# An attention and expert kernel on one core: five steps moved between the last attention unit and the shared expert

## The chip, the cores and the metric

The kernel runs on one core of a Trainium2 chip. The metric is the device time of one execution in microseconds, taken as the median of several runs. The profile is one further execution, recorded by the hardware profiler, with a time of its own.

## What is computed

There are 2048 tokens of 256 numbers. Two layers follow each other; each normalises the tokens, scales and shifts them by a row from a small modulation product, and adds a gated result back. The change lies between the first layer's attention and its feed-forward part. Cut to what matters:

```python
h = layernorm(x) * (1 + ca) + sa
x = x + ga * (softmax(q @ k.T / 4) @ v + h)     # 16 heads of 16, all 2048 tokens
h = layernorm(x) * (1 + cb) + sb
logits = h @ router_w.T                          # 8 experts
top2 = top_k(softmax(logits), 2)                 # shares divided by their sum
moe = sum(share * (silu(h @ gate_w[e]) * (h @ up_w[e])) @ down_w[e] for e, share in top2)
shared = (silu(h @ s_gate_w + b) * (h @ s_up_w + b)) @ s_down_w + b   # 352 wide, every token
x = x + gb * (moe + shared)
```

The second layer (a small relu attention with the first 32 tokens, and a product with binarised weights) comes behind it and is not touched.

## The kernel before

Every engine runs a program of its own, in an order written out by hand; they meet by semaphores. The 2048 tokens are four chunks (0 to 3) of 512, 16 tiles of 128. Nothing reorders an engine's work at run time: whatever stands behind a waiting instruction waits too.

**Attention** is 16 units, one for each chunk of queries and group of four heads. A unit has 16 steps (t = 0 to 15), one for each tile of keys. In a step TensorE (PE) makes four score products (L687), ScalarE (ACT) four exponentials of them, the softmax (L1202, 128x512 each), and TensorE weighs the step before with the values (`weigh`, L721, or in halves, L728), collecting in bank 7 of PSUM. Four banks take the scores in the last unit, so TensorE can be at most about a step ahead of ScalarE. When a unit is done, VectorE (DVE) takes its output out (`leave_output`, L1443) and inverts the sums (`invert_sums`, L1447), GpSimd (POOL) scales and gates it (L2055, L2058), SyncE's queue (SP) moves it in 16 small DMAs (L409, `move_attention`) and GpSimd adds it to x (L2066, `att_s`).

**In the last unit** (NU - 1) the feed-forward part of chunks 0 to 2 already begins beside it, since their attention is complete. For each chunk c: VectorE takes statistics (`statistics(1, c)`, L1342 and L1347), GpSimd makes the inverse deviation (`deviation`, L1973 and L1975), VectorE normalises (`normalise`, L1362), TensorE turns the result in two halves (`turn1`, L782), VectorE scales each half and keeps a high part and a full copy (`both_halves`, `halves`, L1498 and L1501, `h_full_s`), GpSimd subtracts for the low part (`input_rest`, L2146, `h_lo_s`), and TensorE makes the router's logits of it (`logits`, L805). GpSimd also writes the chunk's rows for the routed experts (`tokens_by_row`, L2137 and L2139, 128x1024 each); the next chunk's normalisation waits for the first of the two, as both use one buffer. For the router VectorE subtracts the maximum (`router_logits`, L1515 to L1517, `lg_s`), ScalarE takes the exponential (`router_exp`, L1192, `exp_s`), VectorE ranks the experts (`router_ranks`, L1525 to L1535, `chosen_s`) and makes the shares (`shares`, L1545 to L1550). On ScalarE the exponentials of chunks 0 and 1 are put ahead of a step of the last unit by the table `exps`, of step number to chunk.

**The shared stage** has 12 rounds (n = 0 to 11), three for each chunk. In a round TensorE makes the gate product and the up product (`hidden`, L841, six passes each), ScalarE the silu (L1225), VectorE the gated product (L1669, `t_s`), ScalarE its high part (L1230) and VectorE its low part (L1673), and TensorE the down product of the round before (`down`, L862); the gate product of round n waits for the gated product of round n - 2. `beside_shared(n)` on TensorE and on VectorE puts other work into round n, by one order on each: the sort, the turning and scaling of chunk 3, the last logits in round 7, the ranks of chunk 3 in round 8. ScalarE and VectorE also round the expert weights there (L1212 and L1625). On TensorE the gate products of rounds 0 and 1 stand ahead of the loop, with the last step's value product between them; behind them are the logits of chunk 2.

**The sort** gives each token two slots in a list ordered by expert: 13 small matmuls (L874, L877) and 13 small VectorE instructions (L1562 to L1579), which end in `slot_s`. `sort(0)` covers chunks 0 to 2, `sort(1)` chunk 3. Behind `slot_s`, GpSimd scatters the rows to DRAM with two indirect DMAs for each tile of tokens (`place`, L2191): 24 for the first part, 8 for the second. Only one engine queue holds them, and between them stand the deviation and the residue of chunk 3. SP loads the first routed tiles when all 24 have landed (L519), and TensorE turns them in behind the last rounds (L910).

**The routed stage** takes 46 tiles of 128 slots, each with its expert's weights (L939 for gate and up, L953, L965), and the second layer follows. Its start is the first L939.

## Time and profile before

| what | us |
|---|---|
| median of 3 runs | 1035.29 |
| lowest and highest of them | 1034.99, 1039.31 |
| the profiled execution: its own time | 1034.94 |
| the profiled execution: its span | 1033.2 |
| last unit's softmax, steps 0 to 15 | 701 to 747 |
| shared stage, first gate product to last down product | 749 to 830 |
| routed tiles | 830 to 966 |

The span is what the profiler saw between the first and the last instruction; the execution's time has 1.7 us around it. In every row of a timeline the first number is the start in microseconds from the span's beginning, the second the duration; "x4" is the number of instructions merged into the row, and a bracket says how long the engine was idle before it and who released it. Granted clock 1.00 is TensorE's 2.4 GHz, 0.50 is 1.2 GHz.

### The profile page before, as it was taken

Reading aid. Unit: us, or ns where it says so; the run is one execution under the profiler, and the core shown is the slowest. Engines: PE = TensorE matmul, PEld = TensorE weight load, DVE = VectorE, ACT = ScalarE, POOL = GpSimd, SP = SyncE. Lnnn points to the kernel's source line nnn. Section 1 sums busy time; section 2 is a strip of 40 time slices with the busy share of each in tenths; the row PEclk is TensorE's granted clock in tenths of the full one; section 3 lists DMA queues with packets and bytes.
Section 4 is the critical chain, followed back from the end, with each engine's and each line's share of the span. In section 5 each row is a group of like instructions: output and inputs, shape, how many; then the busy total and the mean of one; then the engine's idle time right before and its main releaser. Section 6 shows DMA issues by size and latency. Waiting matters only on the chain. (4 is left out here: it accounts for less than half of the span.)

```text
span 1033.2 us, 19481 instructions
## 1 busy us (share of the span) xinstructions
PE 974.8 (94%) x7152; PEld 493.8 (48%) x7152; DVE 865.8 (84%) x1148; ACT 678.7 (66%) x1316; POOL 350.1 (34%) x362
## 2 busy tenths in 40 slices
PE   7999999999999999999999999999887979998857
PEld 5453333333333333333333333334366868887646
DVE  5588999999999999999999999984587554575786
ACT  2414777888888888888888888897634234443312
POOL 3286893120110502101201201058438530054553
PEclk8999999999999999999999999999889789998898
DMA  6799000151110110110110101200001135434211
GB/s 219 206 167 188 27 17 7 22 161 38 42 38 7 42 38 7 41 40 7 39 36 11 39 13 35 68 6 7 1 6 71 72 97 159 123 119 129 87 46 62
DMA packets 90131, 65.57 MB, mean 63 GB/s; under 512 B 48406, under 2 KB 77942, under 8 KB 89462
## 3 DMA queue, kind: packets, MB, share of 16 engines
q1 hardware_dynamic: 85334, 54.36, 21.2%
q0 software_dynamic: 3072, 8.39, 2.4%
q10 hardware_dynamic: 1632, 1.58, 0.4%
q8 instruction: 59, 0.97, 0.4%
q14 instruction: 34, 0.28, 0.1%
HBM read 34.93 MB, written 26.74 MB: 60 GB/s over the span
## 5 line engine op out<-in xcount | busy, mean ns | idle before, releaser
L1202 ACT ACTIVATE prob<-ps 128x512 f32<-128x512 f32 x1024 | 546.9, 598 | 99.5 <-PE ps L687 84.4
L1422 DVE TENSOR_REDUCE mxp<-ps 128x2 f32<-128x1024 f32 x480 | 579.5, 1222 | 12.2 <-PE ps L659 7.3
L687 PE MATMUL ps<-qst,kst 50*128 50x512 f32 x1024 | 368.8, 450 | 2.3 <-ACT prob L1202 2.3
L659 PE MATMUL ps<-kst,qst 48*128 48x512 f32 x960 | 332.3, 449 | 0.1
L687 PEld LDWEIGHTS ps<-qst,kst 50*128 50x128 f32 x1024 | 155.7, 186 | 233.3 <-ACT prob L1202 214.6
L728 PE MATMUL ps<-prob,vp 128*32 128x256 f32 x2832 | 226.2, 391 | 0.0
L659 PEld LDWEIGHTS ps<-kst,qst 48*128 48x128 f32 x960 | 131.5, 185 | 12.5 <-issue 6.5
L728 PEld LDWEIGHTS ps<-prob,vp 128*32 128x32 f32 x2832 | 55.7, 108 | 130.6 <-issue 70.1
L2053 POOL TENSOR_TENSOR rec<-o_x,neg 128x16 f32<-128x16 f32 x14 | 40.9, 2920 | 163.0 <-DVE o_x L1443 162.9
L1995 POOL CAST nmp<-nmx 128x16 fp32r<-128x16 f32 x16 | 3.2, 198 | 251.7 <-DVE nmx L1426 230.2
L721 PE MATMUL ps<-prob,vp 128*32 128x512 f32 x632 | 87.3, 625 | 0.0
L1687 DVE TENSOR_TENSOR hdt<-ps,sgt 128x176 f32<-128x176 f32 x46 | 15.6, 340 | 51.9 <-ACT sgt L1255 40.2
L1473 DVE TENSOR_REDUCE mxp<-ps 128x2 f32<-128x1024 f32 x32 | 39.3, 1227 | 15.1 <-PE ps L755 15.1
L1255 ACT ACTIVATE sgt<-ps 128x176 f32<-128x176 f32 x46 | 14.6, 318 | 51.1 <-PE ps L939 44.2
L2221 POOL DMA_INDIRECT yg<-y_slots,slots x32 | 33.0, 1030 | 25.2 <-DVE x L1755 17.2
L939 PE MATMUL ps<-gu_hi,th 128*128 x92 | 36.7, 399 | 1.7 <-ACT th L1248 0.9
L965 PE MATMUL ps<-d_hi,hh 88*128 x92 | 31.7, 345 | 5.2 <-ACT ysb L1268 2.1
L1362 DVE TENSOR_SCALAR xh<-x,mv,rs 128x256 f32<-128x256 f32 x56 | 24.8, 505 | 13.3 <-POOL rs L1975 6.0
L2209 POOL TENSOR_TENSOR x<-x,gsd 128x1024 f32<-128x1024 f32 x4 | 9.7, 2446 | 67.0 <-DVE gb L1716 67.0
L1268 ACT ACTIVATE ysb<-ps 128x256 f32<-128x256 f32 x46 | 17.7, 384 | 22.0 <-PE ps L965 16.5
L939 PE MATMUL ps<-gu_lo,th 128*128 x92 | 31.8, 346 | 0.0
L939 PE MATMUL ps<-gu_hi,tl 128*128 x92 | 31.6, 344 | 0.0
(264 smaller groups left out, 1275.2 us busy)
## 6 DMA issues: line engine op xcount, KB each, us to landing
qst<-q_parts SPq DMA_DIRECT2D x96, 64.0 KB, 2.6
xg<-x_slots SPq DMA_DIRECT2D x46, 128.0 KB
y_slots<-ysb SPq DMA_DIRECT2D x46, 128.0 KB
x_slots<-zero SPq DMA_DIRECT2D x10, 512.0 KB, 3.0
kst<-k_parts SPq DMA_DIRECT2D x18, 256.0 KB, 11.5
k_parts<-parts SPq DMA_DIRECT2D x8, 512.0 KB, 4.2
q_parts<-parts SPq DMA_DIRECT2D x8, 512.0 KB, 6.8
att_t<-att_u SPq DMA_DIRECT2D x256, 8.0 KB, 1.8
```

Of the source, the lines that this page charges most:

```text
L659: last = nc.tensor.matmul(ps[:, 2 * p + b, :], qst[rows, g, a, P * j:P * (j + 1)], kst[rows, GP * g + a, CH * m:CH * (m + 1)], start=True, ...
L687: nc.tensor.matmul(ps[:, score_bank(done), :], kst[rows, GP * g + k // 2, P * t:P * (t + 1)], qst[rows, g, k // 2, :], start=True, stop=Tr ...
L721: last = nc.tensor.matmul(ps[VW * k:VW * (k + 1), 7, :], vp[:, g, t, k, :], prob[:, t % 2, k, :], start=t == 0, stop=t == MT - 1)
L728: last = nc.tensor.matmul(ps[VW * k:VW * (k + 1), 7, cols], vp[:, g, t, k, :], prob[:, t % 2, k, cols], start=False, stop=False, skip_grou ...
L939: last = nc.tensor.matmul(ps[:, 2 + i % 2, 0:2 * I], a[:, i % 2, k, :], b[:].rearrange("p e k n i -> p (e k n i)")[:, bass.ds(e * GW + k * ...
L965: last = nc.tensor.matmul(ps[:, 6, 0:D], a[:, i % 2, n, :], b[:].rearrange("p e n d -> p (e n d)")[:, bass.ds(e * (2 * D) + n * D, D)], st ...
L1202: nc.scalar.activation(prob[:, t % 2, k, :], ps[:, score_bank(u * (G * MT) + G * t + k), :], ACT.Exp, scale=DH ** -0.5).then_inc(p_s, 1)
L1362: nc.vector.tensor_scalar(dst, x_cols(t), mean, rs, ALU.subtract, ALU.mult).then_inc(xh_s, 1)
L1422: nc.vector.tensor_reduce(own, ps[:, 2 * p:2 * p + 2, :], AX.X, ALU.max).then_inc(mx_read, 1)
L1473: nc.vector.tensor_reduce(own, ps[:, 2 * p:2 * p + 2, :], AX.X, ALU.max).then_inc(mx_read, 1)
L2053: nc.gpsimd.tensor_tensor(rec[:], o_x[:, :, DH], neg1[:], ALU.pow).then_inc(rec_s, 1)
L2221: nc.gpsimd.indirect_dma_start(yg[:, m % YG, :], None, y_slots[part], bass.IndirectOffsetOnAxis(ap=slots[:, TPC * d + j, k:k + 1], axis=0) ...
```

## The change

Five things are moved; no instruction is added or taken away.

- ScalarE: the router's exponential of chunk 0 goes from ahead of step 7 to ahead of step 10 of the last unit.
- TensorE: the last step's value product stands ahead of both first gate products of the shared stage, not between them.
- VectorE: the statistics of chunk 2 come before the ranks and shares of chunk 0; the last unit's output is taken out and its sums inverted before the ranks and shares of chunk 1, not behind them.
- TensorE and VectorE: the first sort goes from round 1 to round 2 of the shared stage, on VectorE ahead of the statistics of chunk 3, which were there.
- GpSimd: the residue of chunk 3 stands behind 8 scatters (tiles 0 to 3), not behind 14.

```diff
--- before.py
+++ after.py
@@ -879,17 +879,17 @@
                                             start=False, stop=t == tiles - 1, skip_group_check=True)
                 last.then_inc(sort_ps, 1)
 
+            pe.wait_ge(p_s, NU * G * MT)
+            weigh(NG - 1, MT - 1)
             pe.wait_ge(shared_s, 3)
             pe.wait_ge(tables_s, 3)
             pe.wait_ge(h_full_s, KT * (NC - 1))
             hidden((sg_hi, sg_lo), 0, 0).then_inc(g_ps, 1)
-            pe.wait_ge(p_s, NU * G * MT)
-            weigh(NG - 1, MT - 1)
             hidden((sg_hi, sg_lo), 0, 1).then_inc(g_ps, 1)
             logits(2, 5, 64)
 
             def beside_shared(n):
-                if n == 1:
+                if n == 2:
                     sort(0)
                 if n in (4, 5):
                     if n == 4:
@@ -1204,7 +1204,7 @@
 
             for u in range(NU - 1):
                 unit(u, u == 0)
-            unit(NU - 1, False, exps={7: 0, 15: 1})
+            unit(NU - 1, False, exps={10: 0, 15: 1})
 
             def gate_up_rounded(i):
 
@@ -1605,16 +1605,16 @@
             normalise(1, 1)
             router_logits(0, 2, 0)
             both_halves(1)
+            statistics(1, 2)
             router_ranks(0)
             shares(0)
-            statistics(1, 2)
             normalise(1, 2)
             router_logits(1, 2, 32)
             both_halves(2)
+            leave_output(NU - 1)
+            invert_sums(NU - 1)
             router_ranks(1)
             shares(1)
-            leave_output(NU - 1)
-            invert_sums(NU - 1)
             router(2, 5, 64)
 
             def gate_up_rest(i):
@@ -1638,10 +1638,9 @@
                     gate_up_rest(1)
 
             def beside_shared(n):
-                if n == 1:
+                if n == 2:
                     dve.wait_ge(pv_s, MT * (NU - 1))
                     sort(0)
-                if n == 2:
                     dve.wait_ge(att_s, NU)
                     statistics(1, NC - 1)
                 if n == 3:
@@ -2194,10 +2193,10 @@
 
             place(0, range(0, 1))
             deviation(1, NC - 1)
-            place(0, range(1, 7))
+            place(0, range(1, 4))
             pool.wait_ge(sc_ps, G * MT * NU)
             input_rest(NC - 1)
-            place(0, range(7, PARTS[0][1]))
+            place(0, range(4, PARTS[0][1]))
             pool.wait_ge(pv_s, MT * NU)
             tokens_by_row(NC - 1)
             place(1, range(PARTS[1][1]))
```

## Rows read from the trace of the kernel before

**Rows 1.** The page of the profile, part 1: busy time of each engine

```profile
PE 974.8 (94%) x7152; PEld 493.8 (48%) x7152; DVE 865.8 (84%) x1148; ACT 678.7 (66%) x1316; POOL 350.1 (34%) x362
```

**Rows 2.** Ten-microsecond windows: length, busy time by engine, granted clock, DMA share, GB/s

```profile
720.00:730.00 10.00, 8.47 (x32) 2.78 (x32) 5.33 (x9) 6.20 (x13) 3.96 (x4) 0.66 0.04 4
800.00:810.00 10.00, 10.00 (x42) 9.10 (x43) 0.65 (x4) 1.51 (x2) 7.67 (x8) 0.50 0.24 93
810.00:820.00 10.00, 10.00 (x54) 8.37 (x53) 6.82 (x12) 2.00 (x3) 7.07 (x4) 0.93 0.26 92
```

**Rows 3.** Timeline of ACT, last unit: start, duration, engine, line, operation, [idle before, releaser]

```profile
715.04 2.06 ACT L1202 ACTIVATE prob<-ps 128x512 f32<-128x512 f32 x4 [0.36 <-PE ps L687]
720.76 0.23 ACT L1192 ACTIVATE pr<-lg 128x32 f32<-128x32 f32 x1 [3.65 <-DVE lg L1517]
...
730.09 4.03 ACT L1202 ACTIVATE prob<-ps 128x512 f32<-128x512 f32 x8 [0.58 <-PE ps L687]
...
744.94 2.06 ACT L1202 ACTIVATE prob<-ps 128x512 f32<-128x512 f32 x4 [1.18 <-PE ps L687]
```

**Rows 4.** Timeline of DVE, last unit and shared stage

```profile
717.50 3.23 DVE L1517 TENSOR_TENSOR lg<-ce,r 128x32 f32<-128x32 f32 x1
...
721.37 0.79 DVE L1501 TENSOR_SCALAR h32a<-ps,mcol 128x512 f32<-128x512 f32 x1
...
752.95 2.60 DVE L1531 TENSOR_TENSOR cmp2A<-pr 128x256 f32<-128x256 f32 x1
755.59 0.43 DVE L1532 TENSOR_TENSOR cmp2A<-cmp2A,tri 128x256 f32<-128x256 f32 x1
...
763.72 0.75 DVE L1669 SCALAR_TENSOR_TENSOR hid<-ps,bu,sig 128x512 f32<-128x512 f32 x1
...
769.06 0.25 DVE L1562 SCALAR_TENSOR_TENSOR over<-ps,count 128x96 f32<-128x96 f32 x1
...
772.55 0.17 DVE L1579 TENSOR_SCALAR owner<-ends 1x31 int32<-1x31 f32 x1
...
777.42 0.75 DVE L1669 SCALAR_TENSOR_TENSOR hid<-ps,bu,sig 128x512 f32<-128x512 f32 x1 [0.17 <-ACT sig L1225]
...
788.75 0.81 DVE L1501 TENSOR_SCALAR h32b<-ps,mcol 128x512 f32<-128x512 f32 x1
...
819.94 0.75 DVE L1669 SCALAR_TENSOR_TENSOR hid<-ps,bu,sig 128x512 f32<-128x512 f32 x1
```

**Rows 5.** Timeline of PE, last unit and shared stage

```profile
716.94 0.73 PE L687 MATMUL ps<-qst,kst 50*128 50x512 f32 x4
...
721.53 2.25 PE L687 MATMUL ps<-qst,kst 50*128 50x512 f32 x4 [2.28 <-ACT prob L1202]
...
763.87 0.26 PE L874 MATMUL ps<-chosen,before_bf 128*128 128x96 bf16 x1 [3.43 <-DVE chosen L1535]
...
799.61 0.35 PE L805 MATMUL ps<-rw_hi,hT_hi 128*128 128x8 f32 x1 [4.26 <-issue]
...
830.48 0.42 PE L939 MATMUL ps<-gu_hi,th 128*128 x1 [0.33 <-ACT th L1248]
```

**Rows 6.** Timeline of POOL, last unit and shared stage

```profile
711.76 8.92 POOL L2129 TENSOR_TENSOR d_lo<-d_raw,d_hi 88x4096 fp32r<-88x4096 f32 x1 [0.88 <-DVE xh L1362]
...
752.82 2.45 POOL L2139 TENSOR_TENSOR h_tmA<-h_tmA,rows 128x1024 f32<-128x1024 f32 x1
...
774.47 0.93 POOL L2066 TENSOR_TENSOR x<-x,att_t 128x256 f32<-128x256 f32 x1 [13.22 <-DMA att_t<-att_u]
...
785.16 1.61 POOL L2191 DMA_INDIRECT x_slots<-h_tmA,slots  x1 [0.30 <-issue]
...
798.24 1.28 POOL L2146 TENSOR_TENSOR hT_lo<-h32b,hT_hi 128x512 fp32r<-128x512 f32 x1
...
811.37 0.96 POOL L2191 DMA_INDIRECT x_slots<-h_tmA,slots  x1 [0.30 <-issue]
```

**Rows 7.** Timeline of SP's queue: tile loads, merged

```profile
813.75 23.12 SPq L519 DMA_DIRECT2D xg<-x_slots  x8
```

## The prediction

> **What bounds the kernel now.** I read the page first. The span is 1033.2 us and TensorE is busy for 94% of it [rows 1], so time can only be won where TensorE waits, or where it runs at 1.2 instead of 2.4 GHz. The ten-microsecond windows of the stretch that the diff touches come next: the granted clock was 0.66 from 720 to 730, 0.50 from 800 to 810 and 0.93 from 810 to 820 [rows 2]. Last the timelines, engine by engine, for what the waits hang on. Four places cost time.
>
> - Step 7 of the last unit. The router's exponential stands ahead of step 7's softmax and waited 3.65 us for VectorE's subtraction [rows 3], which took 3.23 us and ended at 720.73 [rows 4], just behind GpSimd's 8.92 us residue of the down weights (711.76 to 720.68) [rows 6]. TensorE then sat idle for 2.28 us and ran its next four score products in 2.25 us instead of 0.73 [rows 5].
> - Step 15, whose softmax started at 744.94 after another wait, with the second exponential ahead of it [rows 3].
> - The step from attention to the shared stage: the first gated product came at 763.72 [rows 4], at the end of VectorE's router work; TensorE idled 3.43 us [rows 5].
> - The last token chunk's logits: TensorE waited 4.26 us, to 799.61 [rows 5]. The page calls this "issue", but POOL had ended the last residue at 799.52 [rows 6]: the residue stands behind 14 scatters, while its second input was there at 789.56 [rows 4]. The clock then stayed low [rows 2].
>
> The chain that ended last holds none of this stretch, as it is followed back only to 980 us; the first routed tile's first product, at 830.48 [rows 5], is my gauge, for everything behind it hangs on it by the same queues.
>
> **The change, part by part.** Savings are shifts of a named event against its own time in the profiled run.
>
> *Exponential at step 10, statistics of chunk 2 ahead of the ranks.* One step takes 2.42 us: 2.06 of softmax and 0.36 of waiting [rows 3]. Step 7 can start at 715.04 + 2.42 = 717.46. At step 8 TensorE has to turn the second half of chunk 1, and waits for VectorE's copy of the first half (721.37 + 0.79 = 722.2 [rows 4]), which does not move: about 1.3 us of idle time stay. I get step 9 at 723.3, the exponential at 725.4 without a wait and step 10 at 725.7 instead of 730.09 [rows 3]. Five steps of 2.42 us lead to 737.8. The statistics of chunk 2 come eight microseconds earlier, so POOL's two row operations on chunk 1 (2.4 us each, like the one of 2.45 [rows 6]) now fall beside the ranks of chunk 0. Such a meeting has a price in the trace: a VectorE comparison took 2.60 us beside POOL's operation, to 0.43 us for the next one [rows 4]. I charge both meetings, 4.3 us in all; the normalisation still ends at about 737.6, 0.5 us behind TensorE's need for it. The second exponential goes at 738.4 and step 15 at 738.7 against 744.94: **-6.2 us**.
>
> *Last value product first, output left ahead of ranks 1.* TensorE has weighed the last step by 741.9 and starts the shared stage at 742.3, when the last half is copied; the product moves into that wait and costs nothing. If the copy came earlier, it would cost its 1.1 us of queue. VectorE takes out the output (about 1 us) and enters the ranks at 743.1; GpSimd's residue and two row operations (to 748.6) hold it as before. Then 1.5 us of ranks, 1.8 of shares, 0.8 of logits, 0.3 of exponential and 2.9 of ranks of chunk 2 lead to 756.0 for the first gated product, against 763.72: -7.7, so **-1.5 us** for this part. The attention's 16 moves start on SP's queue behind GpSimd's gating at 750.0; with the 13.22 us that they took [rows 6] the sum is in x at 764, before the statistics of chunk 3 (770) and ScalarE's third rounding (766) want it.
>
> *First sort in round 2.* On TensorE it stood in an idle stretch and now costs 0.9 us of queue. On VectorE its 13 instructions take 3.7 us (769.06 to 772.72 [rows 4], the first and the last), now ahead of 1.8 us of statistics in one round. The fourth gated product is wanted at about 769.5 and comes at 772.0 instead of 777.42 [rows 4], -5.4: **+2.3 us**. The scatters start at 769.4 instead of 775.71 (the sum's 774.47 + 0.93 + 0.3 [rows 6]).
>
> *Last residue behind 8 scatters.* TensorE gets to the logits at 799.61 - 4.26 - 5.4 = 789.9. Eight scatters end 12.3 us after their start, at 781.7, the residue's first half at 783.0; its second waits for the copy at 784.2 (789.56 - 5.4) and ends at 785.5. So the 4.26 us go, and with them the low clock: 10 us at 0.50 and 1.4 us in the next window [rows 2] are 11.4 us at 1.2 GHz, half of which is 5.7; I take 5.4, as part of the rounds is not TensorE's: **-9.7 us**.
>
> *The tail.* Round 9's gated product stood at 819.94 [rows 4] behind ranks that met GpSimd's row operations; they are now clear of them, and I get 802.3, -17.6: **-2.5 us**. But the row operations of chunk 3, behind the last scatter (807.4 for 812.33 [rows 6]), now meet the low halves of the last rounds: one meeting of about 2.4 us comes back, **+2.3 us**.
>
> That is -6.2 - 1.5 + 2.3 - 9.7 - 2.5 + 2.3 = -15.3 us. One cost no row shows: TensorE will be idle for some 7 us (750 to 757), longer than anywhere here. Below, the low clock lasts no longer than before and it costs 0; above, as long as behind the 4.26 us wait, 11.4 us [rows 2], against some 5 before: (11.4 - 5)/2 = 3.2 us. The wait at step 8 may also pull the clock down, 0 to 2 us. The idle time of 2.28 us, which did so [rows 2, 5], is near the second, the 4.26 us nearest to the first; as VectorE paces part of these rounds I take 1.3 us of the 5.2. Net -14.0 us: 1034.94 - 14.0 = **1020.9 us**, made against the profiled execution's own time, which lies 0.35 us under the median of 1035.29. I do not correct for that.
>
> A scatter took 1.61 us beside VectorE's subtraction of gate weights, 0.96 us at its plainest [rows 6]. The Trainium skill (SBUF — State Buffer, "Who interferes with whom") says that two-operand VectorE work only blocks GpSimd's reads and infers that descriptor writing goes on; by that the scatters would end some 2 us earlier, at 805. The sum would not move, only the margin of the first rival.
>
> **The rivals.**
> *The scatters become the bound.* They keep their 36.6 us (775.71 to 812.33) plus 1.2 us of new idle time. The first tile load left 1.4 us behind the last scatter (813.75 [rows 7] to 812.33 [rows 6]); with some 2 us for the load, an estimate, the first tile is read in at 811, where TensorE wants it at 811: no margin. For it: that tie. Against: an earlier start would widen it. Scatters that start or run 3 us late give 1024.
> *The wait changes owner.* The logits' wait stays because the last copy slips behind sort, statistics and two weight subtractions, or the tail keeps to VectorE's total work. Only the first three terms are left, -5.4: 1029.5. Against: four microseconds of margin (785.5 to 789.9).
> *Slower: the clock stays down.* The place is the 7 us hole ahead of round 0, since sort and hidden products that used to break it have gone or run early. A microsecond at half clock costs half of one, so from 28 us at 1.2 GHz on the gain of 14 is gone; with 45 us of it, most of the rounds between 757 and 815, it is 1020.9 - 1.3 + 22.5 = 1042. For it: 10 us at 0.50 with TensorE busy throughout [rows 2]. Against: it recovered there while the same rounds ran. The Trainium skill (TensorE: Matmul & The Clock Gate, "HAM oscillation — how this bites in real kernels") says that waits inside a loop can throttle the clock anew in each turn; by that rule this rival would hold for as long as rounds wait for VectorE, and the trace agrees only in that short waits of 2.28 us were followed by a low clock.
> *The change does not do what it says.* If each order is only swapped against an equal wait: 1035.
>
> **How the numbers follow.** Forecast 0.68 (its own range 1016 to 1024), scatters 0.12, changed owner 0.10, slower 0.05, nothing 0.05. A measurement of this kernel tells about 0.5% or 5.2 us from nothing, so faster is below 1030.1. The forecast, the scatters and six in ten of the changed owner's cases are faster: 0.86. The rest of it and "nothing" are the same: 0.09. Slower: 0.05. The low end takes the clock's cost at 0 and no meeting in the tail, 1034.94 - 15.3 - 2.3 = 1017.3, and a little for a step 8 without its idle time (1.3): 1016. The high end reaches past the scatters' case and the clock's upper bound to 1028.
>
> **What would show it.** In the changed kernel: no exponential of the router with over 0.5 us of wait in the last unit; step 15 near 739; the first gated product near 756 behind some 7 us of idle TensorE; the fourth near 772; no wait ahead of the last logits, at about 790, and a granted clock near 1 from 795 to 810; the first routed tile near 815. It is wrong if that last event lies after 822, if a window behind 765 shows half clock for over 10 us, or if the tiles wait for their loads.

## The result and the profile after

The changed kernel took 1032.16 us in the median of 19 runs (1028.01 to 1035.57), the kernel before 1036.05 us beside it (19 runs, 1033.45 to 1042.47): a ratio of 0.9958, 95% interval 0.9946 to 0.997. It is faster by 4 us where 14 were forecast. The whole interval is below 1, but the gain is below the 0.5% that I had set as the least that can be told, and the time lies outside the range of 1016 to 1028.

The page of the changed kernel, its busy times; the one profiled execution took 1034.53 us, its span is 1032.7 us. It answers to [rows 1]:

```profile
PE 969.0 (94%) x7152; PEld 492.2 (48%) x7152; DVE 862.9 (84%) x1148; ACT 678.9 (66%) x1316; POOL 350.9 (34%) x362
```

TensorE is busy for 5.8 us less in about the same span: less of its work ran at the low clock, and the time came back as idle time. The ten-microsecond windows say where, with the columns of [rows 2]:

```profile
720.00:730.00 10.00, 8.95 (x58) 3.31 (x56) 9.07 (x19) 8.34 (x18) 7.47 (x7) 1.00 0.07 8
800.00:810.00 10.00, 3.64 (x16) 2.29 (x14) 0.58 (x3) 2.19 (x3) 7.56 (x9) 0.87 0.26 105
810.00:820.00 10.00, 6.13 (x24) 5.15 (x24) 6.69 (x13) 2.08 (x4) 4.86 (x3) 0.62 0.21 66
```

From 720 to 730 the granted clock is 1.00 where it was 0.66. From 800 to 810 TensorE is busy for 3.64 us out of 10; before it was busy for all ten, at 0.50. From 810 to 820 it is busy for 6.13 us, at 0.62. One hole has been filled and another is there. ScalarE's timeline, to be held against [rows 3] (step 15 was at 744.94):

```profile
740.33 2.06 ACT L1202 ACTIVATE prob<-ps 128x512 f32<-128x512 f32 x4
...
801.02 0.23 ACT L1192 ACTIVATE pr<-lg 128x32 f32<-128x32 f32 x1 [5.45 <-DVE lg L1517]
801.27 1.28 ACT L1225 ACT_TABLE_LOAD   x1
805.96 0.68 ACT L1225 ACTIVATE sig<-ps,bg 96x512 f32<-96x512 f32 x1 [3.40 <-remote]
```

The column in brackets is the idle time before an instruction and what ended it; "remote" means that the semaphore it waited for was raised just before, but that no instruction had ended shortly before to raise it. Step 15 came at 740.33. The sigmoid of round 8, at 805.96, is the new thing: it came 3.40 us behind a table load that had ended at 802.55. VectorE, against [rows 4] (first gated product 763.72, fourth 777.42, round 9's 819.94):

```profile
758.03 0.75 DVE L1668 SCALAR_TENSOR_TENSOR hid<-ps,bu,sig 128x512 f32<-128x512 f32 x1
...
772.99 0.72 DVE L1668 SCALAR_TENSOR_TENSOR hid<-ps,bu,sig 128x512 f32<-128x512 f32 x1
...
792.86 0.75 DVE L1668 SCALAR_TENSOR_TENSOR hid<-ps,bu,sig 128x512 f32<-128x512 f32 x1
...
800.35 0.19 DVE L1515 TENSOR_REDUCE r<-ps 128x4 f32<-128x32 f32 x1 [5.35 <-remote]
...
812.37 0.75 DVE L1668 SCALAR_TENSOR_TENSOR hid<-ps,bu,sig 96x512 f32<-96x512 f32 x1 [11.38 <-remote]
...
818.34 0.75 DVE L1668 SCALAR_TENSOR_TENSOR hid<-ps,bu,sig 128x512 f32<-128x512 f32 x1
```

The reduction at 800.35 is the first instruction that reads the last chunk's logits, and waited 5.35 us; round 8's gated product waited 11.38 us, to 812.37. What they need is seen on TensorE, against [rows 5] (logits of the last chunk 799.61, first routed tile 830.48):

```profile
795.85 0.25 PE L805 MATMUL ps<-rw_hi,hT_lo 128*128 128x8 f32 x1
...
797.17 0.40 PE L841 MATMUL ps<-hT_hi,sg_lo 128*96 128x512 f32 x1
...
798.56 0.39 PE L841 MATMUL ps<-hT_hi,su_lo 128*96 128x512 f32 x1
...
803.81 0.39 PE L841 MATMUL ps<-hT_lo,su_hi 128*128 128x512 f32 x1 [0.94 <-issue]
...
813.84 1.22 PE L862 MATMUL ps<-sd_hi,hid_hi 96*128 96x256 f32 x4 [8.94 <-ACT hid_hi L1230]
...
828.88 0.42 PE L939 MATMUL ps<-gu_hi,th 128*128 x1 [0.32 <-ACT th L1248]
```

The last product of the logits started at 795.85 and took 0.25 us: VectorE's reduction came 4.25 us behind its end. The third and fourth rows are the ends of round 8's gate and up products (sg and su). The trace also records when each semaphore is raised, and these times name what was late:

| TensorE's work | ended | its semaphore was raised | who started then |
|---|---|---|---|
| last logits | 796.10 | 800.26 | VectorE's reduction, 800.35 |
| gate product, round 8 | 797.56 | 805.93 | ScalarE's sigmoid, 805.96 |
| up product, round 8 | 798.95 | 812.28 | VectorE's gated product, 812.37 |
| gate product, round 9 | 801.79 | 813.18 | ScalarE's sigmoid, 813.69 (busy until then) |
| up product, round 9 | 804.90 | 813.26 | VectorE's gated product, 818.34 (busy until then) |

ScalarE's own word was prompt: its sigmoid ended at 806.64 (805.96 + 0.68), and its semaphore was raised at 806.65. The gated product needs the up product too, and it was that release which came 13.3 us behind the recorded end. So everything that is late here is a release of TensorE's. TensorE's ends are modelled, so whether its products or only their release came late is not told; it did stop within a product of round 9 that waits for nothing in the program (0.94 us, the row at 803.81). It then stood idle for 8.94 us. On GpSimd, against [rows 6], this is what ran meanwhile, and behind it SP's first tile load, against [rows 7]:

```profile
787.40 2.62 POOL L2145 TENSOR_TENSOR hT_lo<-h32b,hT_hi 128x512 fp32r<-128x512 f32 x1 [1.36 <-DVE h32b L1501]
790.18 0.99 POOL L2190 DMA_INDIRECT x_slots<-h_tmA,slots  x1 [0.16 <-issue]
...
799.07 0.96 POOL L2190 DMA_INDIRECT x_slots<-h_tmA,slots  x1 [0.30 <-issue]
...
809.18 0.96 POOL L2190 DMA_INDIRECT x_slots<-h_tmA,slots  x1 [0.30 <-issue]
```
```profile
812.35 1.78 SPq L519 DMA_DIRECT2D xg<-x_slots  x4
```

The residue stands at 787.40, and behind it 16 scatters run in a row, from 790.18 to 810.14, each 0.96 us behind a gap of 0.30 (the first 0.99 behind 0.16). SP's first tile load, at 812.35, waits for the scatters and for round 8's up product. The last record of a landing is at 811.54, so it was the same late release, at 812.28, that let both SP and VectorE go.

### The profile page after: what moved, and what is told of

Read it like the earlier page. It is cut to its first block and busy times, and to the rows that moved or that the text cites. A ratio compares the mean times of both kernels' runs of the same rounds, so it can differ in the third digit from the quotient of the medians.

```text
span 1032.7 us, 19482 instructions
## 1 busy us (share of the span) xinstructions
PE 969.0 (94%) x7152; PEld 492.2 (48%) x7152; DVE 862.9 (84%) x1148; ACT 678.9 (66%) x1316; POOL 350.9 (34%) x362
## 5 line engine op out<-in xcount | busy, mean ns | idle before, releaser
L2220 POOL DMA_INDIRECT yg<-y_slots,slots x32 | 32.9, 1029 | 25.1 <-DVE x L1754 15.6
L1362 DVE TENSOR_SCALAR xh<-x,mv,rs 128x256 f32<-128x256 f32 x56 | 22.6, 465 | 9.6 <-POOL rs L1974 6.4
## 6 DMA issues: line engine op xcount, KB each, us to landing
kst<-k_parts SPq DMA_DIRECT2D x18, 256.0 KB, 11.4
```

The lines of the kernel that those rows point to most:

```text
L1362: nc.vector.tensor_scalar(dst, x_cols(t), mean, rs, ALU.subtract, ALU.mult).then_inc(xh_s, 1)
L2220: nc.gpsimd.indirect_dma_start(yg[:, m % YG, :], None, y_slots[part], bass.IndirectOffsetOnAxis(ap=slots[:, TPC * d + j, k:k + 1], axis=0) ...
```

## The experiments

All of them start from the changed kernel unless told otherwise. Theory: a long unbroken series of scatters on GpSimd holds up what the other engines wait for. Rivals: code or the table load at that place of the program; one odd execution; a price of the new order itself.

**The changed kernel again, unedited.**

> The changed kernel once more, unedited. If the long waits of round 8 belong to the schedule, VectorE is again idle for over 8 us before round 8's gated product (it was 11.4 us) and the first routed tile starts near 829; the ratio to the kernel before is 0.994 to 0.998. If they were an accident of the one profiled execution, VectorE waits under 3 us there, and the first tile starts near 817, the unprofiled times staying where they are.

1028.74 us (1022.68 to 1035.92, 10 runs), ratio 0.9925 (0.989 to 0.9961). The reduction waited 5.13 us and round 8's gated product 7.86 us, so the stall is no accident of one execution, though both the wait and the ratio lie just outside what I had written. TensorE's up product of round 8 ended at 798.40 and was released at 807.89. Single executions lie 13 us apart.

**Without the 16 scatters behind the residue** (their rows are never written; the tile loads wait for the first eight).

```
-            place(0, range(4, PARTS[0][1]))
```

> The changed kernel with the 16 scatters behind the last residue left out (part of the rows of the routed experts is missing; 8 scatters of the first part stay, and the tile loads wait for those). Scatter theory (the run of scatters on GpSimd holds the other engines up): the waits without a reason in the program go, VectorE sees the last logits within 0.3 us of their end (it took 4.3), round 8's gated product follows within 3 us of them, and the first routed tile starts at 812 to 817. Code theory (VectorE's next block of instructions is late at this place of its program, whatever runs beside it): VectorE still stops for 4 us or more at one of the two places, and the first tile starts after 820.

1018.29 us. VectorE's reduction and gated product, and TensorE's first routed tile:

```profile
796.55 0.18 DVE L1515 TENSOR_REDUCE r<-ps 128x4 f32<-128x32 f32 x1
...
799.48 0.75 DVE L1668 SCALAR_TENSOR_TENSOR hid<-ps,bu,sig 96x512 f32<-96x512 f32 x1 [2.29 <-ACT sig L1225]
```
```profile
815.00 0.42 PE L939 MATMUL ps<-gu_hi,th 128*128 x1 [0.33 <-ACT th L1248]
```

No wait at the reduction (VectorE was busy until then, so the row alone would not show a short delay; in the record no release up to the first tile is over 0.3 us late), 2.29 us for the sigmoid at the gated product, and a first routed tile at 815.00, which is where the prediction had it. The chain that I worked out comes out at its end when the scatters are away. It is one execution, and its time also lacks the scatters' own cost, so this is a bound and no price.

**Code moved:** 64 one-column memsets of an unused tile at the start of VectorE's program.

```
+            for i in range(64):
+                nc.vector.memset(padt[:, i:i + 1], 0.0)
```

> The changed kernel with 64 one-column memsets of an unused tile at the start of VectorE's program, which shift all of its code by 64 instructions and cost nothing there, as VectorE waits for x. Scatter theory: nothing changes, VectorE again waits 8 us or more ahead of round 8's gated product, ratio to the kernel before 0.994 to 0.998. Code theory: the stop moves 64 instructions earlier, to rounds 3 to 5, or goes; if it goes, the first tile starts near 816 and the ratio is 0.983 to 0.988.

1034.62 us, ratio 0.9999 (0.9968 to 1.003), and the stall at the same two instructions (waits of 5.03 and 7.83 us). The ratio is outside the 0.994 to 0.998 that I had expected, but a stall that came from where VectorE's code lies should have moved with it, so this rival fell. The semaphores say the same: in the changed kernel the reduction, the sigmoid and the gated product each started within 0.1 us of its semaphore being raised. The whole trace lies about 5.5 us later as early as step 15 (745.85 for 740.33). The edit also adds a tile and so moves buffers; which of the two costs this was not told apart.

**The residue behind 14 scatters again**, all other parts of the change kept.

```
-            place(0, range(1, 4))
+            place(0, range(1, 7))
             ...
-            place(0, range(4, PARTS[0][1]))
+            place(0, range(7, PARTS[0][1]))
```

> The changed kernel with the last residue behind 14 scatters again, the other four parts kept. My sum: the logits' wait comes back, TensorE waits to about 796, the first routed tile starts 9.7 us later than it would with all parts, if nothing else held it. If the stop of round 8 ends only with the last scatter (about 812), the residue's place is worth little: the first tile starts within 3 us of the changed kernel's 828.9, ratio 0.994 to 0.999. If the residue's place made the stop, there is none here and the first tile starts near 824.

1030.38 us (1029.57 to 1032.17, 10 runs), ratio 0.9958 (0.9944 to 0.9972): what the whole change had in the first comparison, and within the interval of 0.989 to 0.9961 that it had beside this run. TensorE's logits, VectorE's reduction and product:

```profile
795.51 0.34 PE L805 MATMUL ps<-rw_hi,hT_hi 128*128 128x8 f32 x1 [5.53 <-issue]
```
```profile
803.43 0.19 DVE L1515 TENSOR_REDUCE r<-ps 128x4 f32<-128x32 f32 x1 [10.60 <-PE ps L805]
...
807.73 0.75 DVE L1668 SCALAR_TENSOR_TENSOR hid<-ps,bu,sig 96x512 f32<-96x512 f32 x1 [3.66 <-PE ps L841]
```

TensorE waits 5.53 us for the residue, and its products end late at the low clock (the last logits at 803.3). But the reduction follows them at once, and so does the gated product: no stall, though ten scatters run beside it (795.58 to 807.97). The early residue, my largest term, is worth 0.3% in the changed kernel by this pair, which is within the noise.

**The two row operations of chunk 3 in the middle of the 16 scatters.**

```
-            place(0, range(4, PARTS[0][1]))
+            place(0, range(4, 8))
             pool.wait_ge(pv_s, MT * NU)
             tokens_by_row(NC - 1)
+            place(0, range(8, PARTS[0][1]))
```

> The changed kernel with GpSimd's two row operations of chunk 3 (2.36 us each) in the middle of the run of 16 scatters: 8 scatters, the row operations, 8 scatters. If a long unbroken run of scatters holds up what the other engines wait for (my theory), the wait ahead of the last logits' subtraction is at most what it was (to 800), the router's sigmoid and round 8's gated product follow at once (gated product near 803 to 804 instead of 812.4), the last scatter moves to about 814, and the first routed tile comes near 820: about 1022 to 1025. If the stall has to do with something else at that place of the program (code, the table load), it stays: first routed tile at 828 or later, 1030 or more. If any 8 scatters in a row bring it, it comes back at rounds 9 to 10 in the second half and the time lies between.

1027.19 us (4 runs), ratio 0.9899 (0.985 to 0.9947), above the 1022 to 1025 that I had for this theory. The reduction is still 4.3 us late (801.89), but round 8's product is at 806.32, 4.4 us behind it instead of 12.0. A break in the series is worth something. Now the tile loads start at 819.77 and hold the first tile to 824.91.

**Half of the 16 scatters left out** (the last 8; their rows are never written).

> The changed kernel without the last 8 of its 24 scatters (the routed tiles then read rows that no scatter has written). If the stall lasts as long as scatters are being written or landing, it ends near 800: the subtraction at 800 as before, no wait ahead of the sigmoid, round 8's gated product near 803, first routed tile near 818, 1021 to 1023. If it is set off by the first scatters behind the residue and lasts some 15 us by itself, the gated product stays near 812 and the time near 1030. If only the last 8 matter, the subtraction too is at once, at 796.5, and the time is that without any of the 16, 1018.

1018.41 us, one execution. The logits' release came 2.55 us behind their end, the reduction at 794.95 and the gated product at 798.48; I had expected 800 and 803. This is nearly the time without any of the 16. The last of the 8 scatters ended at 796.26 and the last late release came at 797.94; in the changed kernel the 16 ended at 810.14 and the last came at 813.26. The stall reaches little further than the scatters do.

**The kernel before with the early residue and nothing else.**

```
-            place(0, range(1, 7))
+            place(0, range(1, 4))
             ...
-            place(0, range(7, PARTS[0][1]))
+            place(0, range(4, PARTS[0][1]))
```

> The kernel before, with the last residue behind 8 scatters instead of 14 and nothing else changed. By the prediction's term alone it would gain the 4.26 us wait and its low clock, 9 us: 1026. By the theory of the long run it meets the same stall (16 scatters in a row from about 791, logits ending at 799.4, in the same place of the run) and gains nothing: 1033 to 1037. If the stall needs the other parts of the change, it gains 5 to 9 us.

1035.31 us, ratio 0.9996 (0.997 to 1.0021). VectorE:

```profile
803.43 0.19 DVE L1515 TENSOR_REDUCE r<-ps 128x4 f32<-128x32 f32 x1 [5.31 <-remote]
...
815.41 0.75 DVE L1669 SCALAR_TENSOR_TENSOR hid<-ps,bu,sig 96x512 f32<-96x512 f32 x1 [11.33 <-remote]
```

It is the same pair of waits as in the changed kernel, 5.31 and 11.33 us. The stall comes with the residue's place, not with the other parts, and it eats all that the place was to bring.

**Waits for landed scatters inside the series**, behind 4, 8 and 12 of the 16, and behind 4 of the last run of 8 (part B):

```
                 for t in tiles:
+                    if (part, t) in ((0, 6), (0, 8), (0, 10), (1, 2)):
+                        pool.wait_ge(placed[part], 16 * 2 * t)
```

> The changed kernel in which GpSimd waits, behind every four scatters of the run of 16 (and once in the last run of 8), until all scatters so far have landed. If what the other engines wait for is held up by scatters that pile up unlanded, the first of these waits is long (over 4 us) and the stalls go: the subtraction of the last logits near 797, round 8's gated product near 800 to 802. If the writing of the scatters holds the others up and each lands within some 2 us, the stalls shrink to what is left of a group of four (1 to 3 us each), the last scatter lands near 818 and the first routed tile comes at 822 to 825, bound by its load: 1024 to 1028. If neither matters, the gated product stays at 812 and the first tile goes past 830.

1023.84 us (1022.86 to 1026.99, 4 runs), ratio 0.9876 (0.9845 to 0.9907). GpSimd around the first of the waits, then VectorE, then TensorE at the first tile's input:

```profile
792.98 0.96 POOL L2192 DMA_INDIRECT x_slots<-h_tmA,slots  x1 [0.30 <-issue]
795.61 0.96 POOL L2192 DMA_INDIRECT x_slots<-h_tmA,slots  x1 [1.67 <-DMA x_slots<-h_tmA,slots]
```
```profile
795.46 0.19 DVE L1515 TENSOR_REDUCE r<-ps 128x4 f32<-128x32 f32 x1 [1.31 <-PE ps L805]
...
798.39 0.75 DVE L1668 SCALAR_TENSOR_TENSOR hid<-ps,bu,sig 96x512 f32<-96x512 f32 x1 [2.29 <-ACT sig L1225]
```
```profile
818.71 0.66 PE L910 MATMUL ps<-ident,xg 128*128 128x128 f32 x2 [6.42 <-DMA xg<-x_slots]
```

The reduction came 0.1 us behind the last logits (795.10 + 0.25) and the gated product 2.3 us behind the subtraction. The stall is gone. The gap with each wait in it was 1.67 us, however many scatters stood before it, so the scatters do not pile up unlanded. TensorE now waits 6.42 us for the first tile's load, since the last scatter ends at 815.2: the first rival's mechanism, the scatters as the bound.

**The row operations behind the first four of the 16**, 12 scatters in a row behind them.

> The changed kernel with GpSimd's two row operations of chunk 3 behind the first four of the run of 16 scatters (about 795.2 to 800.1), so that no scatter is written while the last logits, the exponential and the sigmoid of round 8 wait, and 12 scatters in a row follow (to about 815.5). If a stall needs scatters being written, there is none at the subtraction (797) and the sigmoid, round 8's gated product comes near 801, and the stall meets round 9 and 10 instead (one of 3 to 5 us between 806 and 817); first tile 822 to 825, 1024 to 1028. If the row operations hold VectorE and the scatters up as much as they break, it is the same as with the row operations in the middle (1027). If the stall only depends on the place in the program, the subtraction is still 4 us late.

1028.77 us, ratio 0.9911 (0.9884 to 0.9939). The reduction came at once (796.65), the gated product at 801.34, and the stall did not come back at rounds 9 and 10 as I had expected: the longest such wait was 1.31 us and the latest release 1.6 us behind its product, at a granted clock of 1.00 from 800 to 810. The time is 5 us over the version with waits though its first tile (823.06) is only 0.7 us later. The rest lies behind the first tile.

**Only the waits in part A, and only the one in part B.**

> The changed kernel with the three waits for landed scatters in the run of 16 alone (behind 4, 8 and 12 of them); the last run of 8 (part B) is unbroken as before. If each unbroken run costs on its own, the first part stays cured (first routed tile at 822 to 823, bound by its load) and the stall beside part B comes back (a wait of 3 to 5 us ahead of a tile's sigmoid or its copy near 834 to 840): 4 us over the version with all four waits, 1026.5 to 1029. If the three waits in the first run do everything, 1024.

> The changed kernel with one wait for landed scatters in part B alone (behind 4 of its 8); the run of 16 is unbroken. If each unbroken run costs on its own, the stalls at the last logits and round 8 stay (gated product 808 to 812, first routed tile 828 to 829) and the 4 us beside part B go: 1025 to 1029 against the changed kernel's 1029 to 1032. If part B's stall costs nothing that ends last, no difference from the changed kernel.

1025.73 us for part A alone, the middle one of three executions (1024.57 to 1025.95), ratio 0.9899 (0.9862 to 0.9936). A fourth took 1366.47 us with a mean granted clock of 0.554, against 0.968 to 0.970 in the three; it has no trace and is left out. 1027.61 us for part B alone, ratio 0.9926 (0.9906 to 0.9945). What part B's wait changes is seen on ScalarE, in the fourth tile's sigmoid, which stands beside that last run of scatters, and in the eighteenth, here of the changed kernel and then of the version with the wait in part B alone:

```profile
843.93 0.32 ACT L1255 ACTIVATE sgt<-ps 128x176 f32<-128x176 f32 x1 [4.63 <-remote]
...
882.23 0.32 ACT L1255 ACTIVATE sgt<-ps 128x176 f32<-128x176 f32 x1 [2.31 <-PE ps L939]
```
```profile
838.99 0.31 ACT L1255 ACTIVATE sgt<-ps 128x176 f32<-128x176 f32 x1
...
876.33 0.32 ACT L1255 ACTIVATE sgt<-ps 128x176 f32<-128x176 f32 x1 [2.29 <-PE ps L939]
```

The first tile stands at 828.88 in the one and 828.94 in the other; from there to the later of these sigmoids it is 53.35 us and 47.39 us. In the seven kernels with that wait the stretch is 47.4 to 50.4 us (50.4 in one, below 49 in the others), in the thirteen without it 51.3 to 53.4, the kernel before among these (52.68). So the kernel before has a stall of this kind too, of some 4 us, which I had not seen. The pauses in place of waits count among those without.

**Small memsets in place of the four waits.**

> The changed kernel in which GpSimd does six small memsets of a tile that nothing uses, at the same four places where the version before waited for landed scatters. It pauses the writing of scatters without asking whether they have landed. If the pause in the writing is what frees the others, the same cure: first tile 820 to 823, 1022 to 1026. If it takes that nothing is left in flight, the stalls come back at least in part (gated product of round 8 past 805, first tile past 826): 1028 or more. The pauses last about as long as the memsets (1 to 2 us); if they last under 0.5 us the run says little.

1038.82 us, ratio 1.0029 (1.0004 to 1.0053). The six memsets took 0.43 us together, so that the gap between two scatters hardly grew, and both waits stayed (5.13 and 10.71 us). The gated products lie some 3 us later from the first on (760.73); this kernel too has an additional tile. It says little, as was said beforehand for this case.

**The kernel before with the four waits, and the changed kernel with the four waits and the late residue.**

> The kernel before with the same four waits for landed scatters (behind 12, 16 and 20 of part A's 24 and 4 of part B's 8). By the theory it loses its stall beside part B (4 us) and pays 1.4 us for the wait that now stands ahead of its residue: 1031 to 1034. The distance to the changed kernel with the waits (1023.8) is what the change is worth without stalls: 8 to 10 us. If the kernel before is helped as much as the changed one (by 8), the waits and the change only add up, and the stall is no answer to where the forecast gain went.

> The changed kernel with the four waits and with its residue behind 14 scatters again. Without stalls the residue's early place is worth what PE waits for it (4 to 5.5 us and a low clock behind), less what the first tile's load takes back: 1026.5 to 1029 against 1023.8 with the early residue. If it is 1024 too, the early residue is worth nothing even without stalls, and the term was wrong in itself.

1035.64 us, ratio 0.9982 (0.9954 to 1.001), and 1030.74 us, ratio 0.9942 (0.9913 to 0.9972). In both TensorE waits 5.6 us for the residue, and the window from 800 to 810 shows what follows, here with the late residue and with the early one:

```profile
800.00:810.00 10.00, 10.00 (x36) 8.35 (x37) 0.58 (x3) 2.19 (x3) 5.33 (x6) 0.50 0.20 78
```
```profile
800.00:810.00 10.00, 10.00 (x56) 8.38 (x55) 9.76 (x17) 3.13 (x5) 5.75 (x6) 1.00 0.16 66
```

Both are slower than I had expected (1031 to 1034, and 1026.5 to 1029). The difference to the version with an early residue is 0.9982 - 0.9876, or 1.1%, 11 us, for the whole change, and 0.9942 - 0.9876, 0.7% or 7 us, for its residue term. Both lean high, for where the residue is late the first wait stands ahead of it and holds it back by about 1.4 us (a gap of 1.67 us instead of 0.30). Without that price, the waits in part A alone (0.9899) against the late residue with no waits (0.9958) put the residue term at 0.6%, 6 us.

**Fewer waits:** behind 4 and 10 of the 16 and in part B; then behind 8 and in part B.

> The changed kernel with two waits in the run of 16 (behind 4 and behind 10 of it) and one in part B. The last scatter lands 1.4 us sooner than with three waits and the first routed tile comes 1 to 1.4 us sooner: 1022.4 to 1023.5. If groups of six already stall the others (the stalls began some 6 us into a run), there is a wait of 1 to 4 us at rounds 9 to 11 and it is 1024 to 1027.

> The changed kernel with one wait in the middle of the run of 16 and one in part B. The last scatter lands 2.8 us sooner than with three waits. If eight in a row stall the others, as in part B, the last logits' subtraction (6 us into the run) is up to 4 us late and round 10 meets the second group: 1024 to 1028. If it takes more than eight, 1021 to 1022.

1020.51 us, ratio 0.9859 (0.9818 to 0.9901), better than expected, and 1029.17 us (1021.54 to 1031.48), ratio 0.9914 (0.9881 to 0.9947), worse than expected. VectorE in the first and in the second:

```profile
796.06 0.19 DVE L1515 TENSOR_REDUCE r<-ps 128x4 f32<-128x32 f32 x1 [1.21 <-PE ps L805]
...
799.00 0.75 DVE L1668 SCALAR_TENSOR_TENSOR hid<-ps,bu,sig 96x512 f32<-96x512 f32 x1 [2.29 <-issue]
```
```profile
799.40 0.19 DVE L1515 TENSOR_REDUCE r<-ps 128x4 f32<-128x32 f32 x1 [5.37 <-remote]
...
812.42 0.75 DVE L1668 SCALAR_TENSOR_TENSOR hid<-ps,bu,sig 128x512 f32<-128x512 f32 x1 [5.02 <-remote]
```

Groups of six at most leave nothing in part A late by over 1.3 us. In groups of eight the reduction is 4.3 us late, and in the second group round 9's product waits 5.02 us and its sigmoid 5.76.

**A pause of the same kind without asking for landed scatters**, and the fastest version once more.

```
+                    if (part, t) in ((0, 6), (0, 9), (1, 2)):
+                        for _i in range(4):
+                            then(nc.gpsimd.memset(veps[:], 0.0))
```

> The changed kernel with a pause in place of each of the three waits of the 4-6-6 version: four small memsets of a scratch tile, each waiting for the one before it (some 0.35 us each, so about 1.7 us between two scatters, what the waits for landed scatters took). Nothing asks whether a scatter has landed. If the pause is what frees the other engines, it is the same as with the waits: subtraction of the last logits near 796, round 8's gated product near 799, first routed tile near 822, 1019 to 1023. If it takes the wait itself (the engine standing still, or nothing in flight), the stalls come back: gated product of round 8 past 804, first tile past 826, 1027 or more.

> The fastest version once more, with more rounds: the changed kernel with waits for landed scatters behind 4 and 10 of the run of 16 and behind 4 of part B. 1020.5 again, 1018 to 1025 in single executions, a ratio of 0.984 to 0.988. If its four executions before were lucky, 1024 as with three waits in part A.

The pause gave 1029.36 us, ratio 0.9937 (0.9913 to 0.9961). GpSimd and VectorE:

```profile
795.34 0.96 POOL L2193 DMA_INDIRECT x_slots<-h_tmA,slots  x1 [0.30 <-issue]
796.29 0.60 POOL L2191 MEMSET veps<- 128x4 f32 x4
797.17 0.97 POOL L2193 DMA_INDIRECT x_slots<-h_tmA,slots  x1 [0.28 <-issue]
```
```profile
798.68 0.19 DVE L1515 TENSOR_REDUCE r<-ps 128x4 f32<-128x32 f32 x1 [2.34 <-PE ps L805]
...
811.58 0.75 DVE L1668 SCALAR_TENSOR_TENSOR hid<-ps,bu,sig 128x512 f32<-128x512 f32 x1 [4.92 <-remote]
```

The four memsets made a gap of 0.87 us, half of the 1.67 that a wait took. The reduction was 1.3 us late instead of 4.3, and round 9's product waited 4.92 us. Half a pause does part of it; whether a full one without the wait would do all is not told. The version with waits behind 4 and 10 gave 1020.59 us (1017.7 to 1026.15, 6 runs), ratio 0.9865 (0.9838 to 0.9891). It beats the kernel before by 14 us and the changed one by 6 to 10, as the changed one stood at 0.9925 or at 0.9958.

## Why the prediction was wrong, point by point

- *Exponential at step 10, statistics ahead* (-6.2): right in mechanism. No exponential in the last unit waited over 0.60 us (I had written 0.5), the clock from 720 to 730 is 1.00, and step 15 came at 740.33, 4.6 us sooner. In the fourteen other traces with this part and no added tile it is at 738.15 to 741.80. The profiled execution had lost 2.3 us before the change begins to act: GpSimd's residue of the down weights started at 714.04, not at 711.76.
- *Last value product, output ahead of the ranks* (-1.5): the first gated product at 758.03 for 756.0, -5.7 so far for -7.7, the same two microseconds. In the fourteen other traces with this part and no added tile it is at 755.9 to 759.5, in the three with the old order at 763.7 to 765.4.
- *First sort in round 2* (+2.3): the fourth gated product at 772.99 for 772.0. Right to a microsecond.
- *Last residue behind 8 scatters* (-9.7): this is the step that failed. Its own half came true: TensorE no longer waits for the residue, the last logits end at 796.1, and round 8's last up product ends 13 us sooner by the record (798.95 for 812.15). I had "so the 4.26 us go, and with them the low clock" and put what the move does to GpSimd's series at nothing, without a reason. It makes 16 scatters in a row where there had been 12 (the first two of the 14 stand ahead of the deviation) and 10 with a residue between them, shifted under the logits, the exponential and the sigmoid of round 8. There TensorE's releases come 4.2 us (the logits), 8.4 us (round 8's gate product) and 13.3 us (its up product) behind the products' ends, and TensorE itself then waits 8.94 us for what hangs on them. In the kernel before the term alone is worth nothing (0.9996); with the series broken by waits it is 6 to 7 us, still less than the 9.7.
- *The tail* (-2.5 and +2.3): round 9's gated product at 818.34 instead of 802.3. With the waits of the first such version it is at 803.38, with the first tile at 822.33; there the load of the tile decides and not rounds. Without the 16 scatters the first tile is at 815.00, as forecast. The +2.3 for the row operations was not measured apart.
- *Clock* (+1.3): the allowance was not needed. From 740 to 800 the six windows fall short of full clock by 0.69 of a window together, in the kernel before by 0.81; in these the lowest is the one of the hole (0.67 from 750 to 760), and from 780 to 800 it is 1.00 again. The Trainium skill (TensorE: Matmul & The Clock Gate, "HAM oscillation — how this bites in real kernels") describes a matmul loop whose clock falls anew behind the wait of each turn; the rounds here show that at most in part, with 0.85 and 0.83 from 760 to 780.
- *The rivals.* The scatters did not become the bound in the changed kernel, as the stall kept TensorE behind them; with the stall gone they are (6.42 us of wait for the load). "The wait changes owner" is the nearest: the gain is that of the other terms. But its mechanism, a late copy, is not what happened. The wait that took the place stands at no instruction that the program makes late, and I had no rival for such a wait. The evidence was there: in the trace of before ScalarE's sigmoid waits 4.60 us at 846.08, beside part B's scatters, and I read no wait behind 830. *The slower rival*, a clock that stays down, did not come: the longest stretch at 0.50 behind 765 is from 807.3 to 817.6, behind the stall.

The Trainium skill (SBUF — State Buffer, "Who interferes with whom") tells how VectorE and GpSimd can block each other through a port that they share. No run here shows a port in the stall: what was late are releases of TensorE, and the instructions that waited for them took their usual time (0.75 us for the gated product).

**Whose releases are late.** From 785 to 850 us the twenty traces record, beside TensorE's, some 2100 semaphore updates of VectorE and ScalarE. None of them is more than 0.3 us behind the end of an instruction that could have made it. TensorE has 34 to 65 in each trace, and all the late ones are its own.

**What stays open.** Shown is that TensorE's late releases come with scatters in a row, go with them, and go in part A when the row is broken by waits into groups of four and six; shown is also that the scatters do not pile up unlanded. Not shown is what in the chip holds them up, nor whether the products themselves or only their releases are held. A count alone is not the rule: with the late residue 12 and then 10 scatters ran in a row, and all waits beside them were released at once. Nor is it TensorE's clock. It ran at 0.50 beside the 10, but at 1.00 beside most of the 12 (780 to 790 in the kernel before) and beside the 12 behind the row operations, where no release was over 1.6 us late. Some scatters in these rows of 12 were longer (up to 2.12 and 1.89 us), but the rows of 10 came at as even a beat as the 16 in the stall. Short groups are not always safe either. In part B the groups of four still have releases up to 2.0 us late. Further on, where GpSimd fetches the experts' results by indirect DMAs (L2220), it does so in groups of 2, 2 and 4 from 936.4 to 948.2, and TensorE's releases beside them come up to 3.2 us late, as they do in the kernel before (2.8 us). What that costs was not measured.

## What to carry to other kernels

When work is moved on one engine's queue, look at what series it leaves behind on that queue, and at who waits beside it. A wait that ends late with its producer long done is a finding by itself, even where it costs nothing now: look for it beside each long row of indirect transfers before moving more work there. Then look at every semaphore that the late instruction waits for, and not only at the last engine seen working: here the sigmoid had ended 5.7 us before, and the up product's release was the late one. Breaking the row in part A twice and in part B once with waits for landed transfers, a gap of 1.67 us each, brought 6 to 10 us, about as much as the change that made the row (4 to 8).

## What the chip showed that I had not expected

- Beside 16 scatters in a row on GpSimd, TensorE's releases come up to 4.2 us (logits), 11.4 us (gate products) and 13.3 us (up products) behind the recorded ends, while VectorE's and ScalarE's are prompt. In part A, with groups of at most six divided by waits, it is 1.3 us or less, and with groups of eight 4.2 us and more again.
- The same kernel's executions spread more with the long series: 1022.7 to 1035.9 us in ten, against 1029.6 to 1032.2 in ten of the kernel that differs from it in the residue's place alone.
- The gap between two scatters with a wait for landing in it is 1.67 us, behind 4, 6 or 8 of them alike (2.22 once), against 0.30 us without; the last landing of part A is recorded 1.25 us (kernel before) and 1.40 us (changed kernel) behind the end of its scatter.
